# Gated cross-attention and a routed expert layer: experts written out on TensorE, zero matmuls in its waits, normalised rows on GpSimd

### What is the reference?

```python
# attention layer, one head
h = layernorm(x)
scores = (h @ Wq + bq) @ (ctx @ Wk + bk).T / sqrt(256)   # masked by the context's mask
x = x + tanh(g_xattn) * softmax(scores) @ (ctx @ Wv + bv)
# routed layer: 8 experts of inner width 1024, two for each token
xt = layernorm(x)
k_scores, k_ids = top_k(softmax(xt @ Wr.T), 2)
k_w = k_scores / (k_scores.sum(-1) + eps)
# expert e, for the tokens that chose it
out_e = (relu(xt @ Wg[e].T) * (xt @ Wu[e].T)) @ Wd[e].T
x = x + tanh(g_ffn) * sum_of_the_two(k_w * out_e)
```

### What was edited?

TensorE's hardware loop over pairs of experts becomes a Python loop, so that experts 1 to 7 each have code of their own; the inner loop over an expert's middle blocks stays. Zero matmuls come into four waits of each batch step: 7 behind the second and 7 behind the third turn of the exponentials, 36 ahead of the ranks, and 26 behind the ranks in place of 36 (now in the last step too). 54 more stand behind the last list, into another PSUM bank. The normalised rows are made by GpSimd, behind its share of the first expert's split, instead of by ScalarE.

```diff
-WARM = 36
+WARM_PICK = 36
+WARM_EXPS = 26
+WARM_TURN = 7
+WARM_LAST = 54
...
+        warm_last = ps[:, 0, 0:256]
...
+            def normalise(b):
+                pool.wait_ge(rstd2_ready, b + 1)
+                if b >= 2:
+                    pool.wait_ge(rows_stored[b % 2], 16 * (b // 2))
+                for t in range(NT):
+                    last = pool.tensor_scalar(rows[b % 2][:, t, 0:D], x_e[b][:, t, 0:D], rstd2[:, t:t + 1],
+                                              shift2[:, t:t + 1], ALU.mult, ALU.add)
+                last.then_inc(xn2_ready, 1)
...
-            for b in range(3):
+            for b in range(NB):
                 pool.wait_ge(x2_made, NT * (b + 1))
...
+                if b == 2:
+                    last.then_inc(first_split, 1)
+                normalise(b)
...
-            def normalise(b):
-                act.wait_ge(rstd2_ready, b + 1)
-                if b >= 2:
-                    act.wait_ge(rows_stored[b % 2], 16 * (b // 2))
-                for t in range(NT):
-                    last = act.activation(rows[b % 2][:, t, 0:D], x_e[b][:, t, 0:D], ACT.Identity,
-                                          bias=shift2[:, t:t + 1], scale=rstd2[:, t:t + 1])
-                last.then_inc(xn2_ready, 1)
...
                     route_exps(a - 1)
                     step_columns(a - 1, range(NT))
-                    normalise(a - 1)
...
             route_exps(NB - 1)
-            normalise(NB - 1)
             step_columns(NB - 1, range(LAST_BY_DVE, NT))
...
                 for i in range(PAIRS):
                     turn_exps(a, i)
+                    if i in (1, 2):
+                        keep_warm(WARM_TURN, listing=a > 1)
...
+                keep_warm(WARM_PICK, listing=a > 0)
                 rank_tokens(a)
-                if a + 1 < NB:
-                    keep_warm(WARM, listing=a > 0)
+                keep_warm(WARM_EXPS, listing=a > 0)
...
             list_tokens(NB - 1)
+            pe.wait_ge(router_read, NG * NB)
+            keep_warm(WARM_LAST, o=warm_last)
...
             expert(0, 0, first=True)
-            with pe.Fori(0, E // 2 - 1) as pair:
-                expert(pair * 2 + 1, 1)
-                expert(pair * 2 + 2, 0)
-            end, both = expert(E - 1, 1)
+            for e in range(1, E):
+                end, both = expert(e, e % 2)
```

More of the change, by code:

```diff
@@ L424, in _ @@
             pool.memset(zero_rows[:], 0.0).then_inc(codes_made, 1)
+            def normalise(b):
[6 more added lines that the diff above has]
+                last.then_inc(xn2_ready, 1)
             pool.wait_ge(first_split_hi, PIECES)
             per = (SPLITS - BY_DVE) // 3
-            for b in range(3):
+            for b in range(NB):
                 pool.wait_ge(x2_made, NT * (b + 1))
[L431 to L435, removed]
+                if b < 3:
+                    for c in range(BY_DVE + b * per, BY_DVE + (b + 1) * per):
+                        cols = slice(c * SPLIT, (c + 1) * SPLIT)
+                        last = pool.tensor_tensor(w_lo[0][:, cols], w_raw[:, cols], w_hi[0][:, cols].bitcast(F32),
+                                                  ALU.subtract)
+                if b == 2:
+                    last.then_inc(first_split, 1)
+                normalise(b)
             for n in range(2):
@@ L1085, in product, with keep_warm @@
                 return pe.matmul(o, lhs[1], rhs[0], start=False, stop=last)
-            def keep_warm(n, listing=False):
+            def keep_warm(n, listing=False, o=warm_ps):
                 for _ in range(n):
@@ L1092, in keep_warm @@
                     else:
-                        pe.matmul(warm_ps, warm_in[:, 0:P], warm_in[:], start=True, stop=True)
+                        pe.matmul(o, warm_in[:, 0:P], warm_in[:], start=True, stop=True)
             pe.wait_ge(warm_ready, 1)
```

### What does the profiler show before the change?

The page is one execution under the profiler, slowest core; times in us unless marked ns, Lnnn a source line. Parts: engine busy times, 40 slices in busy tenths (PEclk is TensorE's granted clock), DMA queues, the critical chain, the costliest instruction groups (busy, mean ns, idle before and its releaser), DMA issues.

```text
span 839.6 us, 15820 instructions
## 1 busy us (share of the span) xinstructions
PE 774.4 (92%) x5881; PEld 735.3 (88%) x5882; DVE 423.1 (50%) x1027; ACT 309.2 (37%) x591; POOL 236.8 (28%) x330
## 2 busy tenths in 40 slices
PE   9997798649999999999989999999998999999991
PEld 6674676439999999999979999999997999999991
DVE  4357977756543364455336443346433554543431
ACT  2504564425332343344324332234322443433330
POOL 1010110021433334333324332334333343333422
PEclk9678958559999999999989999999999999999996
DMA  8830206220522115222411611112521143211111
GB/s 319 297 101 1 103 1 253 101 79 14 189 32 31 27 27 189 32 33 64 138 26 32 188 26 31 25 25 38 181 32 27 25 127 86 32 31 28 29 26 24
DMA packets 27956, 64.42 MB, mean 77 GB/s; under 512 B 3408, under 2 KB 21456, under 8 KB 25360
## 3 DMA queue, kind: packets, MB, share of 16 engines
q0 software_dynamic: 13920, 19.45, 14.1%
q1 hardware_dynamic: 13280, 44.02, 14.0%
q10 hardware_dynamic: 720, 0.46, 0.2%
HBM read 45.69 MB, written 18.22 MB: 76 GB/s over the span
## 4 chain that ended last, share of the span: by engine, by line
PE 84%; DVE 5%; ACT 3%; issue 3%; DMA 1%; POOL 0%; DVEq 0%; POOLq 0%; ACTq 0%
PE ps L1083 24%; PE ps L1084 24%; PE ps L1085 24%; PE ps L1180 5%; PE ps L1253 2%; DMA out_padded<-y_sb,meta 1%; PE ps L1091 1%; PE ps L1158 1%; DVE stats L722 1%; ACT col_step L609 1%; ACT sc L578 1%; PE ps L1133 1%; PE ps L1160 1%; PE ps L1093 1%; PE ps L1170 1%
## 5 line engine op out<-in xcount | busy, mean ns | idle before, releaser
L1083 PE MATMUL ps<-xt_hi,w_hi 128*128 128x256 f32 x1152 | 328.8, 285 | 10.9 <-issue 8.4
L1084 PE MATMUL ps<-xt_lo,w_hi 128*128 128x256 f32 x1152 | 327.9, 285 | 0.0
L1085 PE MATMUL ps<-xt_hi,w_lo 128*128 128x256 f32 x1152 | 327.2, 284 | 0.0
L1083 PEld LDWEIGHTS ps<-xt_hi,w_hi 128*128 128x128 f32 x1152 | 221.0, 192 | 12.7 <-issue 9.7
L1085 PEld LDWEIGHTS ps<-xt_hi,w_lo 128*128 128x128 f32 x1152 | 221.8, 193 | 0.0
L1084 PEld LDWEIGHTS ps<-xt_lo,w_hi 128*128 128x128 f32 x1152 | 221.2, 192 | 0.0
L1030 DVE SCALAR_TENSOR_TENSOR ht<-ps,u_sb 128x512 f32<-128x512 f32 x144 | 99.2, 689 | 203.0 <-ACT u_sb L670 202.8
L670 ACT COPY u_sb<-ps 128x512 f32<-128x512 f32 x144 | 84.7, 588 | 258.5 <-PE ps L1085 258.5
L1083 PE MATMUL ps<-w_hi,ht_hi 128*128 128x256 f32 x536 | 154.1, 288 | 1.3 <-DVE ht_lo L1035 1.3
L1084 PE MATMUL ps<-w_lo,ht_hi 128*128 128x256 f32 x536 | 150.9, 282 | 0.0
L1085 PE MATMUL ps<-w_hi,ht_lo 128*128 128x256 f32 x536 | 150.7, 281 | 0.0
(11 more groups left out here) (174 smaller groups left out, 608.8 us busy)
## 6 DMA issues: line engine op xcount, KB each, us to landing
w_raw<-in_w_experts SPq DMA_DIRECT2D x16, 1536.0 KB, 9.5
rows_dram<-rows SPq DMA_DIRECT2D x4, 1056.0 KB, 4.0
x_e<-in_x SPq DMA_DIRECT2D x4, 1024.0 KB, 14.7
xt<-in_x_t SPq DMA_DIRECT2D x4, 1024.0 KB, 10.5
out_padded<-x_e SPq DMA_DIRECT2D x4, 1024.0 KB, 6.6
out_padded<-y_sb,meta POOLq DMA_INDIRECT x72, 3.8
block_rows<-rows_dram,meta POOLq DMA_INDIRECT x68, 2.8
prep_in<-in_w_small SPq DMA_DIRECT2D x1, 872.0 KB, 4.6
```

What stands on the lines that cost most here:

```text
L1083: pe.matmul(o, lhs[0], rhs[0], start=first, stop=False)
L1084: pe.matmul(o, lhs[0], rhs[1], start=False, stop=False)
L1085: return pe.matmul(o, lhs[1], rhs[0], start=False, stop=last)
```

### How fast was the old version?

| What | Value |
|---|---|
| Median of 3 runs | 841.46 us |
| The profiled execution's own time | 841.5 us |
| Its span in the trace | 839.6 us |
| TensorE busy | 774.4 us (92%) |
| VectorE, ScalarE, GpSimd busy | 423.1, 309.2, 236.8 us |
| Granted TensorE clock, mean | 0.927 |
| Granted clock, 37 to 51 us (attention, first step) | 0.50 |
| Granted clock, 81.5 to 88 us (second step) | 1.00 |
| Granted clock, 115 to 122.5 us (third step) | 0.50 |
| Granted clock, 149 to 156 us (fourth step) | 0.50 |
| TensorE busy, 560 to 640 us | 80.00 us, 674 matmuls |
| TensorE busy, 640 to 720 us | 75.77 us, 620 matmuls |
| TensorE waiting for the choices, four steps | 16.0 us, at most 4.8 us |

### Did it help?

Change in run time: -3.5%.

The changed kernel takes 810.96 us, the median of 10 runs (804.91 to 817.05), beside 841.51 us for the kernel before (10 runs). The ratio is 0.965, with a 95% interval from 0.9598 to 0.9703. The profiled execution took 808.08 us, with a span of 806.4 us and a mean granted clock of 0.975.

What follows compares the result with a forecast made beforehand. TensorE was taken to bound the expert part, and a chain of TensorE, VectorE and ScalarE the part before. Terms: 13 + 12 + 2.5 + 4 - 0.5 + 1 + 1 = 33 us, so 808.5 us, between 799 and 820.

Steps and rivals of the forecast that it cites:

- Written-out experts: Expert part: TensorE's queue empties at the loop's jump back and the clock falls; without the jump 13 us gained.
- Attention at full clock: Third and fourth steps: zero matmuls between turns of the exponentials keep attention at full clock, 6 us each, 12 us gained.
- Fewer zero matmuls behind the ranks: Behind the ranks: 26 at full clock end in time, sparing ScalarE's 1.30 us wait; 4 us over three steps.
- First step, a rise of the clock: First step's attention, at half clock before: a rise counted as less likely than not, 2.5 us.
- Rows by GpSimd: Each step: about 4 us off ScalarE's list, VectorE behind it, 1 us gained; last step costs nothing to 1 us.
- Zero matmuls behind the last list: Ahead of the first expert: 54 matmuls bring full clock, about 2 us, may delay 0.6 us; 1 us gained.

### Why the prediction came out right, and which of its steps were wrong

The forecast was 808.5 us with a range of 799 to 820, and the kernel took 810.96 us against 841.51. The total was right; of its terms one large one was right in cause and size, and several others were off in opposite directions, so that the closeness of the total is in part luck.

**Written-out experts, forecast 13 us: right.** This is the one cause of known size. With the experts written out alone, and every attention at the same clock as before, the stretch of the experts fell by 13.2 us (655.5 to 642.3); with the loop put back into a variant of the changed kernel it rose by 13.5 us (640.9 to 654.4). There were two jumps back of TensorE's loop, each an idle TensorE for about 4.2 us and then some 5 us at 1.2 GHz. The Trainium skill says the like on its page "Runtime: NRT & Kernel Launch", section "Instruction fetch mechanics": fetching runs straight ahead, and a taken branch to a page that is not held stalls until it has been fetched. The trace fits this for the outer loop, with 4.2 us; the jumps of the short inner loop over blocks show no wait of that size. That fetching is what the 4.2 us went into, no run shows by itself.

**Attention at full clock, forecast 6 us each in the third and fourth step, since zero matmuls would fill the gaps between the turns of the exponentials: the size came out in the fourth, for a reason that the runs do not bear out, and was mostly missed in the third.** The fourth step's attention went from 13.70 to 7.36 us, and the step from 31.49 to 22.47 us. But with the zero matmuls between the turns taken out, and then with those ahead of the ranks out too, the fourth attention still took 7.37 us. All six profiles with the normalised rows made by GpSimd kept the clock there, and of the four with these rows on ScalarE only the one that has every zero matmul did; so the rows' move may have done it, or chance, since each kernel was profiled once. The third step gained only 2.8 us, and the second lost 3.8.

**Fewer zero matmuls behind the ranks, forecast 4 us over three steps: this is the step that failed.** The forecast counted as time won the 1.30 us that ScalarE waited in each step while 36 zero matmuls ran, and did not ask when VectorE is ready for the attention's results. In the second step VectorE first takes one 11.1 us after the ranks before the change and 10.8 us after it; the attention's start moved from 9.8 to 7.6 us after the ranks. So TensorE started sooner, filled both attention buffers, stood still for 1.96 us (1.30 us in the third step), and the clock fell to 1.2 GHz inside the attention: 24 matmuls took 8.75 us and not 5.6, and the scores behind them 6.50 and not 4.57. With 26 in place of 36 alone, on written-out experts, the same is seen: the second attention started 8.4 us after the ranks, stood still for 1.39 us and lost the clock, and the step took 31.2 us in place of 28.5. The wait does not always cost the clock: it stands in ten of the profiled attentions (0.9 to 2.0 us), and in two of them, one after 1.96 us, the clock held. With 24 more zero matmuls ahead of the second and third attention the wait went, the steps took 27.7 and 28.1 us in place of 32.0 and 30.8, and the kernel took 806.65 us, with six runs inside 0.6 us.

**First step, a rise of the clock forecast as less likely than not, 2.5 us: much too low.** The profile shows 11.9 us. About 4.5 us of it are no work of the change: the clock stood at 2.4 GHz ahead of the zero matmuls in that run, and the first attention began at 32.72 us; in the kernel with 24 more zero matmuls, the same up to there, it began at 37.18. With the rows moved alone, and no zero matmuls between the turns, the clock stood at 2.4 GHz there as well, and the first attention began at 32.71. The rest is the 7 and 7 zero matmuls between the turns: from the same half clock ahead, the first ranks started at 63.37 us with them and at 70.62 without, 7.25 us. The forecast took them as unlikely to raise a clock that was down; in both profiles that had them and had it down, it rose while they ran.

**Rows by GpSimd, forecast about even: right, for a reason that was not in it.** With the rows back on ScalarE the kernel took 810.64 us, the same. At the end the move costs 1.6 us (20.93 against 19.36 us from the last ranks to the first product), and not because the rows are late: they end 5.3 us after the last ranks either way. 1.3 us of it are VectorE's, where small casts and other small operations take 0.33 to 0.39 us in place of 0.17 beside GpSimd's rows. The Trainium skill's page "SBUF — State Buffer", section "Who interferes with whom", says that GpSimd reads through a port that VectorE's two-port forms of copy, cast and `tensor_scalar` need too, one waiting for the other; the trace agrees as far as these doubled times go, while other small operations between them kept their 0.16 to 0.20 us.

**Zero matmuls behind the last list, forecast 2 us gained and up to 0.6 lost: about right.** From the first to the second turn of the experts' rows it took 9.99 us with the experts written out alone and 8.04 us in the changed kernel, and they end as the gathered rows arrive. They did not hold the clock each time: with the rows on ScalarE it fell in the first expert all the same, and this stretch took 9.53 us. No run leaves out these 54 alone.

**The cause of the measured 30.5 us, then:** 13 us are the two jumps back that are gone, shown both ways. The remaining 17 us or so are TensorE's clock in the first part: in the profiles the first step gained 11.9 us, the second lost 3.8, the third gained 2.8, the fourth gained 9.0, and the stretch to the first expert product lost 0.9. The single parts of the change do not add up there. With the zero matmuls between the turns taken out alone the kernel took 818.76 us; with those ahead of the ranks out too, 817.99; written-out experts with the rows moved alone took 813.38, with 26 for 36 alone 822.62, with neither 828.39. These medians mix runs in which the clock held in different steps. What separates the kernels is how often it failed: in the four profiled kernels with the waits between the turns filled, none of 16 attentions took the 13.5 us or more of half clock throughout, and three lost the clock in part; in the six without, 12 of 24 took that long, and five more lost it in part. Why a particular attention keeps its clock stays open: 2.3 busy microseconds in the 4 us ahead of it went once with a held clock and once with a fallen one. The 12 us by which runs of the kernel before differ are, in size, such a difference in the first step: with the rows moved alone, where the clock stood at 2.4 GHz there, the first ranks began at 58.64 us, and with the experts written out alone, where it did not, at 71.17. No profile shows this for the kernel before itself.

### What carries over to other kernels?

A hardware loop with a long body on the engine that bounds the kernel is worth looking up in the trace at its jump back: here the clock that fell behind it added some 2.4 us to each 4.2 us of idle time. Zero matmuls paid here where they filled a wait that was there anyway, and before some are taken out, or an engine is started sooner, one should ask which wait comes next: the time won here became a wait inside the attention, and the clock fell behind that wait in eight of ten cases. A scatter of many microseconds between runs of one kernel can be a sign that the clock goes another way in different runs; with the attention's waits filled too it shrank from 12 us to 0.6. With TensorE's loop put back beside the same zero matmuls it was 6.6 us.

### What did the runs show that was not expected?

In the first step of the kernel before, TensorE was busy throughout 14 us of attention, and its clock stayed at 1.2 GHz all that time; with the zero matmuls between the turns it rose to 2.4 GHz before the attention began. And with a change of other engines' work alone, the rows from ScalarE to GpSimd, the clock came out the other way in two of the three steps behind it (attentions of 7.37, 13.90 and 13.55 us became 13.53, 14.48 and 7.37); with one profile of each kernel, and runs of one kernel that differ by 12 us, this need not be the move's doing. The Trainium skill's page "TensorE: Matmul & The Clock Gate", section "What's actually happening", says that the chip's watch on activity does not start anew with the kernel, so that the point at which the clock changes varies from run to run; that would fit, and no run here shows it by itself.
